# Output projection in high and low parts, and twelve units in which ScalarE copies both turned halves

### Which function is being tuned?

```python
q, k, v = split_heads(x @ Wq.T + bq), split_heads(x @ Wk.T + bk), split_heads(x @ Wv.T + bv)
scores  = where(adj == 0, -inf, einsum('bhqd,bhkd->bhqk', q, k) / sqrt(32))
out     = einsum('bhqk,bhkd->bhqd', softmax(scores), v)
out     = out.transpose(0, 2, 1, 3).reshape(b, n, 256) @ Wo.T + bo      # the projection
x       = layernorm(x + out)
...                                                                     # second graph layer, layernorm
```

### What was edited?

The weight `wo` and the attention output `ot` are kept as a high part (rounded to F32R) and a low part (the rest), and a tile of the output projection is made of six F32R products in place of two F32 ones. ScalarE writes the high part of `ot`, VectorE the low part. ScalarE copies both turned halves in twelve units. The tables of places are new, and the calls in each `beside` stand in the new order.

```diff
-    BOTH_BY_ACT = (1, 3, 5, 7, 9, 11, 13, 15)
+    BOTH_BY_ACT = (1, 2, 3, 5, 6, 7, 9, 10, 11, 13, 14, 15)
...
                 for c in range(C):
-                    mm = nc.tensor.matmul(m0[:, i * D:(i + 1) * D], ot[:, c, rows], wo[:, c, :],
-                                          start=(c == 0), stop=(c == C - 1))
+                    mm = three_products(m0[:, i * D:(i + 1) * D], ot_hi[:, c, rows], ot_lo[:, c, rows],
+                                        wo_hi[:, c, :], wo_lo[:, c, :], c == 0, c == C - 1)
...
-            pe.wait_ge(w_hi_done, 4)
+            pe.wait_ge(w_lo_done, 4)
             pe_place = {
-                "mask_t0": (0, 2), "pv1_half0": (0, 4), "wo_half1_tile0": (1, 3), "wo_half1_tile1": (2, 3),
-                "x1_half0": (2, 4), "pv1_half1": (3, 3), "x1_half1": (4, 3), "h": (5, 3), "x_tile0": (6, 3),
-                "x_tile1": (6, 3), "node0": (6, 4), "mask_t1": (7, 3), "mask_t2": (7, 3), "q0": (7, 3),
-                "k0": (7, 3), "node1": (9, 3), "q1": (9, 3), "k1": (10, 3), "v0": (11, 3),
-                "wo_half0_tile0": (13, 3), "wo_half0_tile1": (14, 0), "v1": (15, 3), "mask_t3": (15, 3),
+                "pv1_half0": (0, 4), "wo_half1_tile0": (1, 3), "wo_half1_tile1": (1, 4), "pv1_half1": (2, 4),
+                "x1_half0": (3, 4), "x1_half1": (4, 3), "mask_t0": (5, 3), "h": (5, 3), "node0": (6, 3),
+                "mask_t1": (7, 3), "x_tile0": (7, 4), "x_tile1": (7, 4), "q0": (8, 3), "k0": (8, 3),
+                "q1": (9, 3), "node1": (9, 4), "k1": (10, 4), "v0": (11, 3), "v1": (13, 3),
+                "wo_half0_tile0": (14, 3), "mask_t2": (14, 3), "wo_half0_tile1": (15, 3), "mask_t3": (15, 3),
             }
...
             act_place = {
-                "mask_t0": (0, 3), "x1t0": (2, 4), "x1t1": (4, 3), "h": (5, 4), "x0": (6, 3), "x1": (6, 3),
-                "mask_t1": (6, 3), "q0": (7, 3), "k0": (7, 3), "mask_t2": (7, 3), "row_out": (8, 4),
-                "q1": (9, 3), "k1": (10, 4), "row_in": (10, 4), "mask_t3": (15, 3), "exp0": (15, 3),
-                "exp1": (15, 3), "exp2": (15, 3), "exp3": (15, 3),
+                "x1t0": (3, 3), "x1t1": (4, 3), "h": (5, 3), "mask_t0": (6, 4), "x0": (7, 3), "x1": (7, 3),
+                "row_out": (8, 2), "q0": (8, 3), "k0": (8, 4), "row_in": (9, 4), "q1": (9, 4), "k1": (10, 4),
+                "mask_t1": (11, 3), "exp0": (12, 4), "mask_t2": (14, 3), "exp1": (15, 3), "exp2": (15, 3),
+                "mask_t3": (15, 3), "exp3": (15, 4),
             }
...
-                nc.scalar.copy(ot[:, group, half * HALF:(half + 1) * HALF], o_bank[:, 0:HALF]
-                               ).then_inc(ot_done, 1)
+                nc.scalar.copy(ot_hi[:, group, half * HALF:(half + 1) * HALF], o_bank[:, 0:HALF]
+                               ).then_inc(ot_hi_done, 1)
...
+            def ot_low(b, quad):
+                group, half = divmod(quad, C)
+                wait(dve, ot_hi_done, (U // G) * b + quad + 1)
+                cols = slice(half * HALF, (half + 1) * HALF)
+                nc.vector.tensor_tensor(ot_lo[:, group, cols], o_bank[:, 0:HALF], ot_hi[:, group, cols].bitcast(F32),
+                                        ALU.subtract).then_inc(ot_lo_done, 1)
...
             dve_place = {
-                "left0": (2, 1), "left_stats0": (2, 1), "residual1": (3, 1), "moments1": (3, 2),
-                "aggr1": (4, 0), "left1": (4, 0), "left_aggr0": (5, 0), "left_stats1": (6, 0),
-                "left_aggr1": (6, 1), "x0": (7, 0), "x1": (7, 0), "lowest0": (8, 0), "lowest1": (8, 0),
-                "w1": (8, 0), "lowest2": (8, 1), "lowest3": (8, 2), "shift_low": (8, 3), "q0": (8, 3),
-                "k0": (9, 0), "shift_row": (9, 1), "q1": (11, 0), "bend0": (11, 2), "k1": (12, 0),
-                "bend1": (13, 1), "v0": (13, 1), "bend2": (14, 0), "residual0": (14, 3), "moments0": (15, 2),
-                "bend3": (15, 4), "v1": (15, 4), "aggr0": (15, 4),
+                "left0": (1, 2), "residual1": (2, 2), "left_stats0": (3, 0), "moments1": (3, 0),
+                "aggr1": (4, 0), "left1": (4, 1), "left_aggr0": (4, 2), "left_stats1": (6, 0),
+                "left_aggr1": (6, 1), "lowest0": (7, 0), "lowest1": (7, 2), "lowest2": (8, 0),
+                "lowest3": (8, 0), "w1": (8, 0), "x0": (8, 0), "x1": (8, 0), "shift_low": (8, 2),
+                "shift_row": (8, 2), "q0": (9, 1), "k0": (9, 2), "q1": (11, 0), "bend0": (11, 2), "k1": (12, 0),
+                "bend1": (12, 3), "v0": (12, 3), "bend2": (14, 0), "bend3": (15, 0), "v1": (15, 1),
+                "residual0": (15, 4), "moments0": (15, 4), "aggr0": (15, 4),
             }
...
             pool_place = {
-                "x_bo0": (1, 0), "norm0": (2, 0), "x_bo1": (4, 0), "norm1": (4, 0), "late_norm0": (5, 0),
-                "late_norm1": (9, 0), "v1": (11, 0), "z_right": (12, 0), "shift0": (14, 0), "shift1": (15, 0),
-                "shift2": (15, 1), "shift3": (15, 1), "v0": (15, 1),
+                "x_bo0": (1, 0), "norm0": (3, 0), "norm1": (4, 0), "x_bo1": (5, 0), "late_norm0": (7, 0),
+                "late_norm1": (8, 0), "v1": (9, 0), "z_right": (11, 0), "shift0": (13, 0), "shift1": (13, 0),
+                "shift2": (15, 0), "shift3": (15, 1), "v0": (15, 1),
             }
```

More of the change, by code:

```diff
@@ L71, in gat_kernel @@
         qkv_lo = sb("qkv_lo", [P, 3, C, D], F32R)
-        wo = sb("wo", [P, C, D])
+        wo_hi = sb("wo_hi", [P, C, D], F32R)
+        wo_lo = sb("wo_lo", [P, C, D], F32R)
         w1 = sb("w1", [P, C, F + O1])
@@ L99, in gat_kernel @@
         pt = sb("pt", [P, 2 * G, T, HALF])
-        ot = sb("ot", [P, C, N])
+        ot_hi = sb("ot_hi", [P, C, N], F32R)
+        ot_lo = sb("ot_lo", [P, C, N], F32R)
         y = sb("y", [P, T, D])
@@ L189, in gat_kernel @@
         pv_done = sem("pv_done")
-        ot_done = sem("ot_done")
+        ot_hi_done = sem("ot_hi_done")
+        ot_lo_done = sem("ot_lo_done")
         wo_done = sem("wo_done")
@@ L400, in pv @@
                     wait(pe, v_cur_done, C * b + group + 1)
-                wait(pe, ot_done, quads_before)
+                wait(pe, ot_lo_done, quads_before)
                 for kt in range(T):
@@ L516, in last_layer1 @@
                 pv(U // G - 1, c)
-                wait(pe, ot_done, 4 * c + 4)
+                wait(pe, ot_lo_done, 4 * c + 4)
                 wait(pe, y_done, 2 * c + 1)
@@ L569, in beside @@
                 def beside(*at):
-                    if not has_prev and at == pe_place["mask_t0"]:
-                        mask_transposed(0)
                     if has_late and at == pe_place["pv1_half0"]:
@@ L581, in beside @@
                         out_projection(1, 1)
+                    if has_late and at == pe_place["pv1_half1"]:
+                        pv1(1, m2)
                     if has_prev and at == pe_place["x1_half0"]:
@@ L585, in beside @@
                         x1_transposed(0, m1)
-                    if has_late and at == pe_place["pv1_half1"]:
-                        pv1(1, m2)
                     if has_prev and at == pe_place["x1_half1"]:
@@ L591, in beside @@
                         x1_transposed(1, m2)
+                    if not has_prev and at == pe_place["mask_t0"]:
+                        mask_transposed(0)
                     if has_prev and at == pe_place["h"]:
@@ L595, in beside @@
                         layer1_h()
+                    if has_prev and at == pe_place["node0"]:
+                        wait(pe, h_copied, 2 * c + 2)
+                        node_broadcast(0, m2)
+                    if not has_prev and at == pe_place["mask_t1"]:
+                        mask_transposed(1)
                     if has_next and at == pe_place["x_tile0"]:
@@ L605, in beside @@
                         x_transposed(a, 1, m1)
[L606 to L612, removed]
                     if has_next and at == pe_place["q0"]:
@@ L617, in beside @@
                         qk_tile(1, 0, m1)
+                    if has_next and at == pe_place["q1"]:
+                        wait(pe, qk_lo_done, 4 * a + 1)
+                        qk_tile(0, 1, m0)
                     if has_prev and at == pe_place["node1"]:
@@ L620, in beside @@
                         node_broadcast(1, m2)
-                    if has_next and at == pe_place["q1"]:
-                        wait(pe, qk_lo_done, 4 * a + 1)
-                        qk_tile(0, 1, m0)
                     if has_next and at == pe_place["k1"]:
@@ L629, in beside @@
                         v_half(0, m0)
+                    if has_next and at == pe_place["v1"]:
+                        wait(pe, qk_lo_done, 4 * a + 4)
+                        v_half(1, m1)
                     if has_main and at == pe_place["wo_half0_tile0"]:
-                        wait(pe, ot_done, 4 * b + 3)
+                        wait(pe, ot_lo_done, 4 * b + 3)
                         if has_next:
@@ L634, in beside @@
                         out_projection(0, 0)
+                    if not has_prev and at == pe_place["mask_t2"]:
```

(69 more changed lines are left out.)

### What does the profiler show before the change?

One profiled execution on the slowest core, in us unless ns is written; L12 is line 12 of the kernel. 1 busy time (PEld: TensorE's weight loads), 2 busy tenths in 40 slices (PEclk: granted clock), 3 DMA queues, 4 the chain that ended last, 5 costly groups with the idle time before them and its releaser, 6 DMA issues. The chain is left out here.

```text
span 850.0 us, 24983 instructions
## 1 busy us (share of the span) xinstructions
PE 824.5 (97%) x6856; PEld 674.2 (79%) x6856; DVE 711.2 (84%) x2306; ACT 719.2 (85%) x1717; POOL 635.3 (75%) x860
## 2 busy tenths in 40 slices
PE   7899999999999999999999999999999999999975
PEld 5677888887888888788887888878788888878755
DVE  5777888889888898888989888888988889888855
ACT  4998888898988888898988889889888988889934
POOL 3647496886969779596877969688696977869864
PEclk9999999999999999999999999999999999999998
DMA  7324241423414143241424324142341414333101
GB/s 227 96 57 95 64 104 48 129 81 96 111 49 113 51 120 90 83 102 59 114 62 111 99 73 101 53 119 74 99 111 50 114 46 127 83 89 97 39 2 50
DMA packets 60895, 74.13 MB, mean 87 GB/s; under 512 B 15936, under 2 KB 33984, under 8 KB 60864
## 3 DMA queue, kind: packets, MB, share of 16 engines
q1 hardware_dynamic: 55904, 68.73, 30.3%
q10 hardware_dynamic: 4704, 4.49, 2.0%
q0 software_dynamic: 256, 0.52, 0.2%
HBM read 14.94 MB, written 8.42 MB: 27 GB/s over the span
## 5 line engine op out<-in xcount | busy, mean ns | idle before, releaser
L1216 POOL TENSOR_SCALAR probs<-probs,rden 128x512 f32<-128x512 f32 x512 | 349.1, 698 | 159.8 <-DVE rden L907 159.6
L901 DVE CUSTOM_DVE_ANT_0 probs<-s_bank,mask 128x512 f32<-128x512 f32 x512 | 337.0, 685 | 78.7 <-PE s_bank L382 69.9
L683 ACT ACTIVATE probs<-probs,row_min 128x512 f32<-128x512 f32 x512 | 371.8, 727 | 9.5 <-DVE row_min L901 9.2
L389 PE MATMUL pt_bank<-ident,probs 128*128 128x128 f32 x2048 | 269.6, 273 | 1.6 <-POOL probs L1216 0.6
L389 PEld LDWEIGHTS pt_bank<-ident,probs 128*128 128x128 f32 x2048 | 236.7, 140 | 40.7 <-issue 9.7
L382 PE MATMUL s_bank<-k_stack,q_stack 96*128 96x512 f32 x512 | 195.4, 446 | 4.2 <-DVE row_min L901 2.8
L690 ACT COPY pt<-pt_bank 128x512 f32<-128x512 f32 x256 | 149.8, 585 | 29.8 <-PE pt_bank L389 29.1
L405 PE MATMUL o_bank<-pt,v_cur 128*32 128x256 f32 x2048 | 123.8, 382 | 0.7 <-ACT pt L690 0.7
L382 PEld LDWEIGHTS s_bank<-k_stack,q_stack 96*128 96x128 f32 x512 | 87.6, 189 | 34.4 <-issue 17.2
L683 ACT ACTIVATION_READ_ACCUMULATOR probs<-probs,row_min 128x1 f32 x512 | 100.1, 195 | 0.0
L405 PEld LDWEIGHTS o_bank<-pt,v_cur 128*32 128x32 f32 x2048 | 60.2, 109 | 44.3 <-issue 10.6
(11 more groups left out here) (114 smaller groups left out, 1213.0 us busy)
## 6 DMA issues: line engine op xcount, KB each, us to landing
q_stack<-q_hi SPq DMA_DIRECT2D x252, 64.0 KB, 2.0
k_stack<-k_hi SPq DMA_DIRECT2D x248, 64.0 KB, 2.0
x_in<-in_x_dram SPq DMA_DIRECT2D x16, 512.0 KB, 3.6
q_stack<-q_lo SPq DMA_DIRECT2D x128, 64.0 KB, 2.0
k_stack<-k_lo SPq DMA_DIRECT2D x124, 64.0 KB, 2.0
out_dram<-z SPq DMA_DIRECT2D x15, 512.0 KB, 3.4
shift_rows<-shift_scratch ACTq DMA_DIRECT2D x15, 256.0 KB, 3.5
probs<-in_adj_dram SPq DMA_DIRECT2D x1, 1024.0 KB, 7.3
```

The lines of the kernel that those rows point to most:

```text
L389: mm = nc.tensor.transpose(pt_bank[:, s, kt, :], probs[:, u % RING, s, kt * P:(kt + 1) * P], ident[:, :])
L683: nc.scalar.activation(p, p, ACT.Exp, bias=row_min[:, u % RING, s:s + 1], scale=-1.0, accum_out=den[:, u % RING, s:s + 1]).then_inc(exp_do ...
L901: nc.vector.tensor_tensor_reduce(probs[:, u % RING, s, :], s_bank[:, s, :], mask0[:, 2 * place(u)[1] + s, :], 1.0, TOP, ALU.add, ALU.min, ...
L1216: nc.gpsimd.tensor_scalar(p, p, rden[:, u % RING, s:s + 1], 1.0, ALU.mult, ALU.mult).then_inc(normed, 1)
```

### What were the times without the change?

| what | value |
|---|---|
| time, median of 3 runs | 854.77 us (853.55 to 855.63) |
| the profiled execution's own time | 851.87 us |
| its span | 850.0 us |
| TensorE busy, products | 824.5 us, 97% |
| ScalarE busy | 719.2 us, 85% |
| VectorE busy | 711.2 us, 84% |
| GpSimd busy | 635.3 us, 75% |
| mean granted TensorE clock | 0.997 of full speed |

### What was expected?

TensorE was taken as the bound. Cheaper tiles give 9 us back, new places cost 3 us, setup and tail about 1 us: 5 us less, so 850 us, with a range of 843 to 859 us.

### Did it help?

| kernel | median | runs |
|---|---|---|
| before | 854.16 us | 853.26 to 855.63 |
| changed | 870.22 us | 869.07 to 871.23 |

The account below looks back on a forecast made before the run.

Parts of the forecast that it names:

- TensorE bounds this kernel: Whole span: TensorE is busy for 97%, its products almost without a wait, so its sequencer's time per unit is what counts.
- A new tile is 0.14 us cheaper, 64 tiles give back 9 us: Output projection on TensorE: three products cheaper than the full-precision one by 0.14 us a tile; 64 tiles save 9 us.
- The unit price: TensorE's unit with output projection: an old tile costs 0.84 us, the six products of a new tile about 0.70 us.
- The new places cost 0.2 us a batch: TensorE's order: some full-precision work moves between two scores from beside the transposes; charged 0.2 us a batch, 3 us in all.
- The longer setup and one subtraction in the tail cost 1 us: Start and end of the kernel: the weight's low part in setup and one tail subtraction cost about 1 us.
- ScalarE's idle time can hold the copies: ScalarE over the span: 64 more copies of 0.47 us, 30 us, fit its idle time of 15% or 130 us.
- VectorE gets lighter: VectorE over the span: it loses 64 copies of 684 ns and gains 64 short subtractions.
- both stay off the path on average: ScalarE and VectorE do not bound on average, though a dense stretch of ScalarE can hold up TensorE's transposes.
- The way to a slower time: Units 5 to 7: ScalarE's 8.6 us against TensorE's 7.2; stalls of 0.7 us a batch would end at 860 us.
- a chance of 0.24: Whole kernel: the chance given to a time slower by over 0.2%.

### Why was the prediction wrong?

**The main cause.** The change was to give 5 us and cost 16 (854.2 to 870.2 us). The time of the changed kernel is set by its new order of work. The new tables alone, with the old projection and the old share of copies, take 875.4 us against 854.2, and whatever is added or taken away under them, the time stays between 870.2 and 875.4: without the twelve units of copies 871.9, with the old projection 873.7, without VectorE's subtraction 871.1 (in that kernel the low part of the output is left out). In this order TensorE waits about 4.0 us of a batch instead of 2.5. This is an estimate from the distances between its starts, each against the smallest seen for the same two kinds of instruction. The largest single piece is in unit 7: unit 6 has become short for TensorE, 1.83 us, while a unit in which ScalarE copies both turned halves takes ScalarE 2.36 us, and the transposes of unit 7, which wait for ScalarE's copy of unit 6, take 1.47 us where they take 0.79 unhindered. Units 4, 15 and 0 bring another 1.2 us. As unit 7 had 0.30 us of waiting in the kernel before too, these units together weigh more than it does. With eight units of copies the wait of unit 7 is as long, and is for VectorE's mask instead: the new tables put a search for the smallest edge ahead of it. With the tables alone unit 15 loses more than unit 7 (0.97 and 0.76 us), and there VectorE has an edge step and the sum of V ahead of its masks, which it had behind them under the old tables. What is shown by the runs is that the order as a whole costs this. Which of its entries are to blame is open: those named here are candidates, and none was moved alone. That the added time consists of these waits is read from the traces. One block of it put back a unit earlier in the changed kernel (x turned in unit 6, q0 and k0 in unit 7) took the wait out of the transposes and made one of 1.2 us in front of q0, and 878.5 us in all.

**Why the old order was no way out.** The projection in three products on the old tables takes 889.5 us. There VectorE waits 67.4 us in front of subtractions of 0.42 us, for ScalarE's high part, which itself waits for TensorE's product with V. VectorE runs a fixed list, so masks, copies and sums behind the subtraction come late. With the subtraction left out, and with it every wait for its result, this kernel took 853.1 us (the low part of the output is then missing): it is the whole of the 35 us. The projection and the twelve units of copies together on the old tables took 903.7 us, so the new tables take 33 us off what the other two parts would cost; they pay for it with a level of 870 to 875.

**Step by step.**

- "TensorE bounds this kernel", because it is busy for 97% and waits for almost nothing in the window. This is where the reading began to fail. TensorE had the longest busy time, but ScalarE's and VectorE's lists were fitted so closely to it that each part of the change alone, though none gives TensorE more work, cost 18 to 35 us. TensorE's busy time stayed the same (824.5 and 823.8 us) while the span grew by 17.5. The Trainium skill, in "Perfetto Trace Analysis", section "Identifying the Most-Contended Engine", says that the busy share of matmuls is a poor measure of how near TensorE is to its limit, and names the rate of useful arithmetic and the busy share of weight loads instead. In this trace weight loads took 79% of the span before and 78% after, less than ScalarE's 85% and VectorE's 84% before, and TensorE waited some 2.5 us of a batch of 50.35; so the trace agrees that the 97% overstated how far TensorE alone set the time.
- A new tile is 0.14 us cheaper, 64 tiles give back 9 us. The unit price held: a unit with one tile took 2.06 us, as forecast, and with two tiles in a unit 2.77 us against 3.07 under the same tables. The gain in time did not: 3.5 us in each of the two pairs of kernels that differ by the projection alone under the new tables (875.4 and 871.9, 873.7 and 870.2), and on the old tables, even without the subtraction, none that could be measured in the whole time (853.1 and 853.5) and 0.19 us in a batch. TensorE came earlier to its waits.
- The new places cost 0.2 us a batch, because full-precision work stands between scores. Failed, and this is the main failure. I priced the tables by TensorE's own work, and that was the wrong quantity: with the tables alone the work fell (47.9 to 47.7 us a batch), and the waiting rose from 2.5 to 4.1 us. **This term, 3 us in the sum, measured 21 us, and it is the step that turned the sign.**
- The longer setup and one subtraction in the tail cost 1 us. This stays open: the start of the profiled execution was 2.0 us longer and its end 2.2, but starts that were built alike differed by 2.5 us.
- ScalarE's idle time can hold the copies, VectorE gets lighter, "both stay off the path on average". Failed. On the old tables the copies alone cost 18.5 us, though a copy held ScalarE for 0.47 us as read and its idle time covered the sum four times. Idle time adds up over a batch; the waits arise in single units. In unit 7, q0 waits 0.79 us instead of 0.30, because the copy of unit 6 stands ahead of the rounding of x that q0 needs. In unit 15 it is 0.78 us instead of 0.14, because unit 14 takes TensorE only 1.37 us and its second copy now comes from ScalarE. VectorE got lighter by busy time with the copies alone (675.4 us, 711.2 before), and that helped nobody; in the changed kernel it was busier than before (717.2 us), though the copies that it lost took 43.8 us and the subtractions 27.0.
- The way to a slower time was named at the right place: ScalarE's copies in units 5 to 7, stalls of 0.7 us a batch, 860 us. The trace has 0.68 us of waiting in unit 7, plus 0.15 in unit 8. That the size agrees is in part luck, as the cause named was the copies: without the twelve units of them the same place waits 0.75 us, for VectorE (871.9 us in all). It was priced as the only stall, where units 4, 15 and 0 brought another 1.2 us, and a chance of 0.24 was too low for it. I had reckoned that ScalarE needs 8.6 us for units in which TensorE has 7.2, and took the average over the batch as an answer to that.

### What carries over to other kernels?

In a pipeline of fixed lists, price a move by what every engine has to do in that unit, not by the work it adds to the busiest engine: wherever a unit of one list gets shorter than the unit of an engine whose result it needs next, the difference can come back as a wait, and work taken from the busiest list turns into waiting. An instruction of 0.4 us that waits for another engine's fresh result costs its engine the wait as well (67.4 us over 64 subtractions here, 1.05 us each), so count the chain and not the duration. And where a change has several parts, time each alone and all but each: here every part alone was slower, and only all combinations together showed that the new order makes the other two parts cheap and sets a level of its own.

### What did the runs show of the hardware?

The distance between starts of the F32R products of 128x256 was 0.12 us, and six of them held TensorE about 0.15 us less than the two full-precision products that they replace (each of which shows as two instructions). A wait of TensorE can be recorded for less than it is: in unit 7 of the changed kernel the profile names 0.49 us of idle time ahead of the second transposes, while the distance to the next score is 0.68 us longer than unhindered (1.47 and 0.79 us), and in unit 15 it names none where 0.2 us are missing between the transposes and the projection. Distances between starts showed such waits where the list of waits did not.
